# Attention and mixture of experts: sorting all batches by expert in two groups, with a region per expert and a scatter per batch

### What is the reference?

```python
x = x + attention(layernorm(x), ctx, Wq, bq, Wk, bk, Wv, bv, Wo, bo)   # 16 heads
xt = layernorm(x).reshape(2048, 256)
probs = softmax(xt @ router_w + router_b)          # 8 experts
gate, idx = probs.max(-1), probs.argmax(-1)
out_all = einsum('th,ehd->ted', xt, expert_w) + expert_b
x = x + (gate * out_all[token, idx]).reshape(x.shape)  # one expert a row
```

### What was edited?

Batches 0 to 4 and 5 to 7 are two sorted groups; the dense pass is gone. Each expert has a region of the buffer that could hold the whole group, so a batch's rows are known from the counts of the batches ahead of it: ranks, rows and scatter are done batch by batch. The buffers are zeroed in 18 transfers of 1 MB (8 before, 2.4 MB in all). The list of slots (17 and 13) is made per group; a slot's first row is read into a register of SyncE. The products are stored from ScalarE's queue, in compact order, and gathered per group.

```diff
+    GROUPS = (range(0, 5), range(5, B))
+    CAP = [len(g) * SQ for g in GROUPS]
+    GT = [len(g) * T for g in GROUPS]
+    SLOTS = [n + NE - 1 for n in GT]
+    ZT, FT = 4, 8
+    FILLS = [(NE * cap // P + NE) // FT for cap in CAP]
...
-                plan = [("pv", k, 1), ("S", step, 0), ("mx", m, 0), ("S", step, 1), ("oT", k, 0), ("oT", k, 1),
-                        ("x2T", k - 1, 0), ("q", f, 0),
-                        ("pv", step, 0), ("aT", k, 0), ("S", step, 2), ("mx", m, 1), ("S", step, 3), ("wo", k, 0),
-                        ("v", f, 0), ("lg", k - 1, 0), ("nm", m, 0), ("xT", f + 1, 0)]
+                plan = [("pv", k, 1), ("S", step, 0), ("mx", m, 0), ("S", step, 1), ("x2T", k - 1, 0),
+                        ("oT", k, 0), ("oT", k, 1), ("q", f, 0), ("pv", step, 0), ("lg", k - 1, 0), ("aT", k, 0),
+                        ("S", step, 2), ("mx", m, 1), ("S", step, 3), ("rank", k - 1, 0), ("wo", k, 0),
+                        ("v", f, 0), ("nm", m, 0), ("xT", f + 1, 0)]
...
+        TAIL = [("pv", L, 1), *tiles(0, 1), ("oT", L, 0), ("oT", L, 1), *tiles(1, 2), ("x2T", E, 0), *tiles(2, 3),
+                ("aT", L, 0), ("lg", E, 0), *tiles(3, 4), ("wo", L, 0), *tiles(4, 6), ("rank", E, 0), *tiles(6, 8),
+                ("x2T", L, 0), *tiles(8, 9), ("lg", L, 0), *tiles(9, 11), ("rank", L, 0), *tiles(11, ST)]
...
+            for g in range(2):
+                for n in range(FILLS[g]):
+                    sp.dma_start(sorted_x[g][n * FT * P:(n + 1) * FT * P].rearrange("(p a t) d -> p a t d", p=P, t=ZT),
+                                 zeros[:].unsqueeze(1).broadcast_to([P, FT // ZT, ZT, DM])).then_inc(s_zfill[g], 16)
+            for g in range(2):
+                sp.wait_ge(s_tile_row[g], 2)
+                sp.wait_ge(s_scattered[g], 16 * GT[g])
+                for n in range(FIRST[g], FIRST[g] + SLOTS[g]):
+                    first = nc.sync.value_load(tile_row[0:1, n:n + 1], min_val=0, max_val=NE * CAP[g] + (NE - 2) * P)
                     if n >= XRING:
                         sp.wait_ge(S["xsT"], n - XRING + 1)
+                    sp.dma_start(xs[n % XRING][:], sorted_x[g][bass.ds(first, P), :]).then_inc(s_xs[n % XRING], 16)
...
+            def scatter(b):
+                pool.wait_ge(S["row"], b + 1)
+                pool.wait_ge(S["xn2"], T * (b + 1))
+                if b == GROUPS[group_of[b]][0]:
+                    pool.wait_ge(s_zfill[group_of[b]], 16 * FILLS[group_of[b]])
+                for t in range(T * b, T * (b + 1)):
+                    g.indirect_dma_start(sorted_x[group_of[b]][:, :],
+                                         bass.IndirectOffsetOnAxis(ap=row[:, t:t + 1].bitcast(U32), axis=0),
+                                         xn2[:, b, t % T], None).then_inc(s_scattered[group_of[b]], 16)
...
-                if valid(k) and k < E:
+                if valid(k - 1):
+                    scatter(k - 1)
+                if valid(k):
                     norm2(k)
...
+            scatter(E)
             norm2(L)
+            scatter(L)
+            for n in range(2):
+                pool.wait_ge(S["back"], n + 1)
+                for r in range(YRING):
+                    pool.wait_ge(s_ys[r], 16 * len(range(r, FIRST[n] + SLOTS[n], YRING)))
+                pool.wait_ge(s_scattered[n], 16 * GT[n])
+                for b in GROUPS[n]:
+                    for t in range(T * b, T * (b + 1)):
+                        g.indirect_dma_start(xn2[:, b, t % T], None, sorted_y[n][:, :],
+                                             bass.IndirectOffsetOnAxis(ap=back[:, t:t + 1].bitcast(U32), axis=0)
+                                             ).then_inc(s_back[b], 16)
...
+            def put_y(n):
+                act.wait_ge(S["y_sb"], n + 1)
+                g = 0 if n < FIRST[1] else 1
+                act.dma_start(sorted_y[g][(n - FIRST[g]) * P:(n - FIRST[g] + 1) * P, :], ys[n % YRING][:]).then_inc(s_ys[n % YRING], 16)
...
+            def rows(b):
...
+                v.tensor_tensor(row_e[:], rank[:, 0:T], filled[g][:].unsqueeze(1).broadcast_to([P, T, NE]),
+                                ALU.add).then_inc(S["row_e"], 1)
...
+                v.tensor_tensor(filled[g][:], rank[:, T], filled[g][:], ALU.add).then_inc(S["filled"], 1)
...
+                if valid(k - 1):
+                    logits(k - 1)
+                    route(k - 1)
                 if valid(m):
                     maxima(m, 1)
                     neg_max(m)
+                if valid(k - 1):
+                    rows(k - 1)
                 if valid(k):
                     residual(k)
+                if k - 1 == GROUPS[0][-1]:
+                    tile_list(0)
...
+                elif kind == "rank":
+                    rows(n)
+                    if n == L:
+                        tile_list(1)
+                        way_back(1)
...
+                    if n == 3:
+                        gates(0)
+                        way_back(0)
+                    if n == FIRST[1]:
+                        gates(1)
+                    if n >= FIRST[1] + 3:
+                        combine(n - FIRST[1] - 3)
```

More of the change, by code:

```diff
@@ L37, in xattn_moe_kernel @@
     QRING = 3
-    RB = B - 2
-    RT = RB * T
-    ST = RT + NE - 1
+    GROUPS = (range(0, 5), range(5, B))
+    group_of = [0 if b in GROUPS[0] else 1 for b in range(B)]
+    CAP = [len(g) * SQ for g in GROUPS]
+    GT = [len(g) * T for g in GROUPS]
+    SLOTS = [n + NE - 1 for n in GT]
+    FIRST = [0, SLOTS[0]]
+    ST = sum(SLOTS)
+    ZT, FT = 4, 8
+    FILLS = [(NE * cap // P + NE) // FT for cap in CAP]
     XRING, YRING = 6, 4
@@ L46, in xattn_moe_kernel @@
     out_v = out.rearrange("b (p i) d -> b p i d", i=T)
-    sorted_x = nc.dram_tensor("sorted_x", (ST * P, DM), F32, kind="Internal").ap()
-    sorted_y = nc.dram_tensor("sorted_y", (ST * P, DM), F32, kind="Internal").ap()
+    sorted_x = [nc.dram_tensor(f"sorted_x{g}", (NE * CAP[g] + NE * P, DM), F32, kind="Internal").ap()
+                for g in range(2)]
+    sorted_y = [nc.dram_tensor(f"sorted_y{g}", (SLOTS[g] * P, DM), F32, kind="Internal").ap() for g in range(2)]
     with ExitStack() as ctx:
@@ L68, in xattn_moe_kernel @@
         upto = sb("upto", [P, NE, NE])
-        iota_t = sb("iota_t", [P, ST])
-        iota_rows = sb("iota_rows", [P, RT])
+        iota_t = sb("iota_t", [P, max(SLOTS)])
+        iota_rows = [sb(f"iota_rows{g}", [P, NE, GT[g]]) for g in range(2)]
+        region = [sb(f"region{g}", [P, NE]) for g in range(2)]
         half_of = sb("half_of", [P, RG, PAR])
@@ L126, in xattn_moe_kernel @@
         ohg = sb("ohg", [P, NT, NE])
[L128 to L137, removed]
+        oh = sb("oh", [P, B, T + 1, NE], BF16)
+        filled = [sb(f"filled{g}", [P, NE]) for g in range(2)]
+        row_e = sb("row_e", [P, T, NE])
+        row_f = sb("row_f", [P, NT])
+        row = sb("row", [P, NT], I32)
+        over = [sb(f"over{g}", [P, NE, GT[g]]) for g in range(2)]
+        tiles_of = sb("tiles_of", [P, 2, NE])
+        prefix = sb("prefix", [P, 2, NE, NE])
+        end_tile = sb("end_tile", [P, 2, NE])
+        past = [sb(f"past{g}", [1, SLOTS[g], NE]) for g in range(2)]
+        before_it = [sb(f"before_it{g}", [1, SLOTS[g], NE]) for g in range(2)]
         exp_f = sb("exp_f", [1, ST])
         exp_of = sb("exp_of", [1, ST], I32)
-        zeros = sb("zeros", [P, DM])
+        rest = sb("rest", [1, 2, NE])
+        tile_f = sb("tile_f", [1, ST])
+        tile_row = sb("tile_row", [1, ST], I32)
+        shift = sb("shift", [P, 2, NE])
+        back_e = sb("back_e", [P, max(GT), NE])
+        back_f = sb("back_f", [P, NT])
+        back = sb("back", [P, NT], I32)
+        zeros = sb("zeros", [P, ZT, DM])
         xs = [sb(f"xs{n}", [P, DM]) for n in range(XRING)]
@@ L149, in xattn_moe_kernel @@
                  "scores exp pv pv_sb oT rec onorm aT aT_sb wo_ps x2 bn2 ag2 var2 rstd2 xn2 x2T x2T_sb "
-                 "lg_ps lg oh all acc out "
-                 "sort_c oh_z zeros zfill rank sortd st exp_of scattered xsT xsT_sb y y_sb comb").split()
+                 "lg_ps lg oh out "
+                 "sort_c oh_z zeros rank row_e filled row st back_st back xsT xsT_sb y y_sb comb").split()
         S = {n: sem("s_" + n) for n in names}
@@ L155, in xattn_moe_kernel @@
         s_ys = [sem(f"s_ys{i}") for i in range(YRING)]
[L156 to L160, removed]
+        s_back = [sem(f"s_back{b}") for b in range(B)]
+        s_rt = [sem(f"s_rt{b}") for b in range(B)]
+        s_gate = [sem(f"s_gate{g}") for g in range(2)]
+        s_elg = [sem(f"s_elg{g}") for g in range(2)]
+        s_zfill = [sem(f"s_zfill{g}") for g in range(2)]
+        s_scattered = [sem(f"s_scattered{g}") for g in range(2)]
+        s_exp_of = [sem(f"s_exp_of{g}") for g in range(2)]
+        s_tile_row = [sem(f"s_tile_row{g}") for g in range(2)]
         s_xload = [sem(f"s_xload{b}") for b in range(B)]
-        def group(t0):
-            return 0 if t0 == 0 else 1 + (t0 - RT) // T
```

(212 more changed lines are left out.)

76 lines of the change are left out of this document (11 added, 65 removed).

### Where does the old version spend its time?

The page is one execution under the profiler, slowest core; times in us unless marked ns, Lnnn a source line. Parts: engine busy times, 40 slices in busy tenths (PEclk is TensorE's granted clock), DMA queues, the critical chain, the costliest instruction groups (busy, mean ns, idle before and its releaser), DMA issues.

```text
span 202.3 us, 4378 instructions
## 1 busy us (share of the span) xinstructions
PE 177.6 (88%) x1523; PEld 122.0 (60%) x1523; DVE 117.9 (58%) x384; ACT 79.9 (39%) x169; POOL 67.6 (33%) x104
## 2 busy tenths in 40 slices
PE   0596999999999999999999998429999999999960
PEld 0464875676877777777676866215646867754420
DVE  0338755357744765285265736803798377778963
ACT  2225257656574755756556575110102332200000
POOL 3408551401804407205023050687430000017760
PEclk9999999999999999999999999955999999999998
DMA  5999990000000000000000000122250646624574
GB/s 148 233 364 374 383 336 0 3 2 3 2 3 0 3 0 3 2 3 0 5 0 3 0 3 0 52 78 105 81 156 26 205 138 190 198 79 142 181 248 158
DMA packets 18099, 19.78 MB, mean 98 GB/s; under 512 B 2998, under 2 KB 15518, under 8 KB 18078
## 3 DMA queue, kind: packets, MB, share of 16 engines
q1 hardware_dynamic: 16080, 15.68, 23.9%
q0 software_dynamic: 1152, 3.15, 5.0%
q10 hardware_dynamic: 846, 0.67, 1.4%
HBM read 10.84 MB, written 8.65 MB: 96 GB/s over the span
## 4 chain that ended last, share of the span: by engine, by line
PE 62%; POOL 11%; DVE 9%; issue 9%; DMA 5%; DVEq 3%; POOLq 1%; ACT 1%; ACTq 0%
PE bank L886 8%; PE s_ps L866 8%; PE bank L956 7%; PE bank L916 6%; PE bank L971 6%; PE bank L847 5%; POOL xn L400 5%; PE bank L943 4%; PE bank L989 3%; PE s_ps L1009 3%; PE bank L925 3%; DVE ys L687 2%; PE bank L949 2%; DMA x_sb<-in_x_dram 2%; PE bank L963 2%
## 5 line engine op out<-in xcount | busy, mean ns | idle before, releaser
L562 DVE TENSOR_REDUCE smax<-bank 128x4 f32<-128x308 f32 x64 | 26.1, 470 | 36.2 <-PE bank L847 36.1
L479 ACT ACTIVATE probs<-s_ps 77x512 f32<-77x512 f32 x64 | 32.7, 590 | 20.6 <-PE s_ps L870 20.6
L971 PE MATMUL bank<-we_sb,xn2T 128*128 128x512 f32 x64 | 30.1, 625 | 0.0
L338 POOL TENSOR_TENSOR rstd<-mv,minus_half 128x2 f32<-128x2 f32 x8 | 5.7, 706 | 60.6 <-DVE mv L542 60.5
L866 PE MATMUL s_ps<-qT,kz 32*77 32x256 f32 x256 | 23.4, 389 | 0.0
L400 POOL DMA_INDIRECT xn<-sorted_y,row x12 | 11.7, 976 | 34.5 <-DMA sorted_y<-ys 31.1
L1009 PE MATMUL s_ps<-we_sb,xsT 128*128 x76 | 20.6, 394 | 0.8 <-ACT xsT L487 0.5
L971 PEld LDWEIGHTS bank<-we_sb,xn2T 128*128 128x128 f32 x64 | 12.7, 202 | 14.1 <-issue 13.9
L765 DVE SCALAR_TENSOR_TENSOR x_sb<-bank,ohg,x_sb 128x256 f32<-128x256 f32 x32 | 15.4, 480 | 4.2 <-PE bank L971 3.8
L886 PE MATMUL bank<-probs,vaug 77*32 77x256 f32 x256 | 17.5, 386 | 0.0
L751 DVE SCALAR_TENSOR_TENSOR x_sb<-be_sb,ohg,x_sb 128x256 f32<-128x256 f32 x32 | 15.5, 484 | 3.1 <-issue 3.1
(11 more groups left out here) (110 smaller groups left out, 272.4 us busy)
## 6 DMA issues: line engine op xcount, KB each, us to landing
xs<-sorted_x SPq DMA_DIRECT2D x19, 128.0 KB, 2.2
sorted_y<-ys SPq DMA_DIRECT2D x19, 128.0 KB, 1.8
x_sb<-in_x_dram SPq DMA_DIRECT2D x8, 256.0 KB, 7.2
we_sb<-in_L_ffn_expert_w_dram SPq DMA_DIRECT2D x8, 256.0 KB, 6.3
out_dram<-x_sb SPq DMA_DIRECT2D x6, 256.0 KB, 2.6
sorted_x<-zeros SPq DMA_DIRECT2D x5, 256.0 KB, 6.1
sorted_x<-zeros SPq DMA_DIRECT2D x3, 384.0 KB, 6.2
be_sb<-in_L_ffn_expert_b_dram SPq DMA_DIRECT2D x8, 128.0 KB, 5.9
```

What stands on the lines that cost most here:

```text
L479: a.activation(probs[:, n % U].rearrange("p r s -> p (r s)"), s_ps[r][0:SK, :], ACT.Exp).then_inc(S["exp"], 1)
L562: v.tensor_reduce(smax[:, i, 4 * r:4 * r + 4], bank_of["mx", b, k][:, 0:4 * SK].rearrange("p (h k) -> p h k", k=SK), AX_X, ALU.max).then_i ...
L971: last = m_(dst[:], xn2T[:, c, t // T % 2, t % T * P:(t % T + 1) * P], we_sb[:, c, 2 * e2:2 * e2 + 2, :].rearrange("p e n -> p (e n)"), st ...
```

### What were the times without the change?

| | us |
|---|---|
| median of three runs | 204.56 (204.39 to 204.62) |
| profiled execution | 204.02 |
| its span | 202.3 |
| TensorE busy (matmul) | 177.6, 88% |
| VectorE busy | 117.9, 58% |
| ScalarE busy | 79.9, 39% |
| GpSimd busy | 67.6, 33% |
| share of TensorE in the chain that ended last | 62% |

### Did it help?

New time over old: 1.043, so slower.

The changed kernel takes 213.99 us (median of four, 211.92 to 215.26) against 204.59: 1.043 times the time before, interval 1.035 to 1.050. It is slower by 9.4 us. Ratios and their intervals leave out executions over 1.5% above the fastest of the same kernel; medians and ranges take in all.

A forecast was written before the change was run, and what follows sets the result against it. TensorE was taken to set the attention steps' pace, with sort, tiles, gathers and stores chained behind. Tail beginning near 133, last result stored near 192 and span ending near 206 gave 206.5 us, range 197 to 214.

The forecast's parts named there:

- the last batch's norm: In the tail, TensorE was to wait 3 us for the last batch's scatter and second norm.
- about 6 us later at the tail: Attention steps: stalls from scatters ahead of the second norm, plus 0.3 us per rank product, delay the tail 6 us.
- the second tile list: In the tail, TensorE was to wait 3 us while VectorE makes the second tile list.
- the late combines: In the tail, TensorE was to wait 4 us for combines whose gathers are late.
- The tail begins near 133: End of the attention steps: along the new path the tail was to begin near 133.
- a stall of nearly 3 us: Last attention step: scatters ahead of the norm and the earlier transpose were to stall it nearly 3 us.
- the stalls of the middle steps: Attention steps: scatters ahead of the norm and the earlier transpose were to stall each step 0.5 to 1 us.
- Slots for dense products: TensorE: dense pass of some 27 us goes, 30 sorted tiles for 19 add about 15; near 12 us gained.
- The hole at the old sort: At the old sort, most of TensorE's hole was to go, some 6 us gained.
- The end: After the last tile's store: 6 of 16 gathers, then combine and store, about 15 us.
- The zero fill: Buffer zeroing: 18 transfers of 1 MB should be done in time, at the early loads' rate.

### Why was the prediction right in its direction and short in its size?

The forecast was 206.5 us, 197 to 214, slower at 0.61; measured were 213.99. The direction held, but the loss was 9.4 us and not 1.9. The median lies 0.01 us inside the upper edge and two of its four executions beyond it (214.32 and 215.26), so that the range held by luck.

**The main cause.** GpSimd is handed a batch's scatters ahead of the next batch's layernorm, which TensorE waits for. In the tail the norm could have begun at 147.9; it began at 153.35, behind a wait for the scatters' row numbers (to 150.7) and two scatters of 1.3 us. That makes a hole of 4.62 us in TensorE's work, and behind the hole its granted clock is at 0.50, the 1.2 GHz level, for most of 7 us (a slow stretch, below). Putting the last batch's norm ahead of the previous batch's scatter, and nothing else, brought the kernel to 203.33 us, 10.7 less; 8.2 us of it lie where the hole and its slow stretch had been, and part of the rest is chance. With these two statements exchanged the changed kernel is level with the kernel before (0.990 of its time, 0.985 to 0.995). Which way of sorting is the faster one is not shown by that, since the kernel before also has a hole, 5.15 us, behind a norm that GpSimd did after four scatters, and was not repaired:

```profile
132.36 0.73 POOL L338 TENSOR_TENSOR rstd<-mv,minus_half 128x2 f32<-128x2 f32 x1
...
134.44 1.09 PE L963 MATMUL bank<-ident,xn 128*128 128x128 f32 x4 [5.15 <-POOL xn L341]
```

**The step that failed: the clock was left out of the sum.** The forecast priced each stall by its length: about 6 us later at the tail, then 3 us for the last batch's norm, 3 for the second tile list, 4 for the late combines. The last three measured 4.62, 3.06 and 3.73 us, near enough. But each of the four holes was followed by a stretch at a granted clock of 0.50, where a slot's products take 1.71 us for 0.86, and the sum had no term for that, although the kernel before showed it behind its own hole (granted clock 0.62 over 10 us). Summed over windows behind the holes, length times the share of the clock not granted, it is 3.4, 3.4, 1.7 and 1.7 us, about 10 us. It was shown by itself: idle products put into the first two of the holes, with the waits ending as before, brought the kernel from 213.99 to 206.01 us. In the profiled executions it was 5.3 us for 8.4 from the end of the first hole to the last output projection, and 5.0 for 8.2 from the end of the second to the rank product: 3.2 us less behind each, near the 3.4 of the sum. From the last output projection of the steps to the landing of the last store the forecast had 59 us (133 to 192) and the changed kernel took 66.6 (132.4 to 199.0): for these 7.6 us the clock behind the last three holes gives 6.8, and their greater length 1.4. The Trainium skill, "TensorE: Matmul & The Clock Gate", Part 1, says that the throttled state is the default and that activity releases it. The traces of these two holes agree: 0.50 behind them with nothing in them, 1.00 once they were filled.

**The tail begins near 133: right, for half a reason.** The forecast had the steps end 6 us later because of the scatters and the rank products. The last output projection came at 132.40, 8.0 us later than before. But part of that was a slow stretch that the forecast did not have: 3.4 us of clock behind the last step's hole of 2.53 us. And the scatters were not the only cause of the hole: with the norm ahead of them in the steps, 1.99 us of it stayed. The rest came from TensorE's new order: the transpose of the norm's result stands ahead of the attention's two transposes and is asked for too early. With both put back the hole was 0.97 us, the clock did not fall, the projection came at 126.13 and the kernel took 206.93 us, 7.1 less. The forecast knew of the earlier transpose and had put a stall of nearly 3 us there, which fits the 2.53, but no slow stretch behind it; that its 133 came out is luck in part, since the stalls of the middle steps were smaller (0.3 to 0.75 us) than the 0.5 to 1 us forecast.

**Slots for dense products: the saving was real and was eaten.** About 12 us of TensorE time was forecast as saved; its busy time fell by 8.7 (177.6 to 168.9), with a part of what is left done at half clock. The hole at the old sort (5.15 us) went as forecast, and four holes of 13.9 us in all came in its place.

**The combines: right, and dearer than said.** 4 us were forecast for VectorE standing in a combine while TensorE waits for it; the hole was 3.73 us. With the combines behind all slots the kernel took 208.78 us, 5.2 less, about the hole and its slow stretch (3.73 and 1.7).

**The end: right, a little shorter.** From the landing of the last product's store to the end about 15 us were forecast; it was 12.9 (199.0 to 211.9), six gathers 1.25 us apart, 2.73 us of landing, combine and store. That store landed 7 us later than forecast (199.0 for 192), by the clock behind the holes above all.

**The zero fill: right.** It keeps the DMA engines full to about 70 us, but the first scatter, at 62.42, was released by its row numbers from VectorE and not by the fill, and the first output projection stands at 45.79 for 45.80 before.

The single repairs give 10.7, 8.0, 7.1 and 5.2 us and do not add up to the loss of 9.4: the change had also removed work and the wait at the old sort, and the repairs overlap, since a filled or closed hole takes the slow stretch with it. No run has all of them together.

### What carries over to other kernels?

A short wait of TensorE costs its length and, most times here, a slow stretch behind it, 1.7 or 3.4 us for waits of 2.5 to 4.6 us in the changed kernel; price both, and close or fill such holes first. In an engine's list, put what another engine waits for ahead of what only a later stage needs, the more so if the latter has a wait of its own: here the norm ahead of the scatter, which waited for its row numbers, and the slots ahead of the combines, which waited for the gathers. When a stage is moved earlier in one engine's list, check that the result it reads still comes in time in the step with the least work, since the slack of a middle step is gone there.

### What did the runs show that was not expected?

The same hole does not always cost the same. A hole of 1.99 us (with the norm first in the steps) was followed by a slow stretch, one of 0.97 us (with the transpose put back as well) was not. Behind a hole of 2.53 us in the last step the last output projection began at 132.40 in the changed kernel and at 130.90 with the tail's norm first, where nothing had been altered up to there. And of two holes in that run's tail, 2.61 and 2.60 us, the first was followed by a clock of 1.00 and the second by 0.52:

```profile
155.00:160.00 5.00, 2.39 (x13) 1.65 (x13) 3.93 (x23) 1.09 (x3) 1.92 (x2) 1.00 0.31 108
160.00:165.00 5.00, 5.00 (x26) 3.96 (x27) 2.02 (x5) 1.41 (x4) 0.00 (x0) 1.00 0.61 179
...
172.00:175.00 3.00, 0.44 (x2) 0.20 (x2) 0.91 (x3) 0.37 (x1) 2.30 (x3) 1.00 0.97 265
175.00:178.00 3.00, 2.87 (x8) 2.32 (x9) 1.55 (x4) 0.34 (x1) 2.18 (x3) 0.52 0.89 266
```

The single executions scatter as well (211.9 to 215.3 us for the changed kernel in four, 200.8 to 208.1 with the tail's norm first in ten), but so do those of the kernel before (203.2 to 206.6 and 203.0 to 205.8 in thirteen each), so that the clock behind the holes is not shown to be the reason. What decides whether a hole of this length costs its slow stretch, and how long a one, was not found out.

A float32 product of 128x256 shows as two rows: nine of them are the x18 that took 4.05 us, about 0.45 us a product. Whoever divides a row's time by its count gets half the price.
